# A three-layer interaction network in chunks: pair subtraction on VectorE, another order at the beginning and in the last chunk

## The diff under test

The pair subtraction `low16` moves from GpSimd to VectorE for all groups but the first, and ScalarE's copies of the pairs wait accordingly. At the beginning W1 is loaded right behind b0 and doubled ahead of the other VectorE work, two of the four weight copies go to VectorE, the low part of W1 is made on GpSimd, layer 0 of chunk 1 comes behind A and Q and ahead of P on VectorE and on TensorE, ScalarE's three pair copies of the first group come in chunk 1 behind the casts of A and P, and the loads are issued in another order. In the last chunk VectorE makes the low parts of Q and S, TensorE's order is A, P, C, Q, S, R, and layer 2 of the last eight chunks is split in halves. The output is stored in two halves of columns, each behind its own semaphore, and three of the four last stores are ScalarE's.

```diff
                         copy_rows(c + 8, 0, s_rows)
-                if k == 0 and (i + 1 < NS):
+                if k == 0 and 1 <= i < NS - 1:
...
                     sp.wait_ge(s_r16, i + 1)
+                    sp.wait_ge(s_l16, i + 1)
...
                     spread_hb(c + 1)
-                if c + 3 < NC:
+                if 1 <= c < NC - 3:
...
                     sp.wait_ge(s_rep, 16 * (NC - BUFS))
-                if c + 2 < NC:
+                if 1 <= c < NC - 2:
...
             for half in range(2):
-                copy_rows(0, half, s_first)
+                copy_rows(0, half, s_first[half])
...
                 copy_rows(c, 0, s_top)
-            sp.wait_ge(s_first, 32)
+            sp.wait_ge(s_first[0], 16)
             load_x4(0)
+            sp.wait_ge(s_first[1], 16)
...
             load_pairs(0)
-            for c in range(1, BUFS):
-                copy_rows(c, 1, s_slab)
-            load_hi(0, 0)
...
             load_lo(1, 1)
-            sp.wait_ge(s_wrot, 3)
+            load_hi(0, 0)
+            sp.wait_ge(s_prep, 7)
+            sp.wait_ge(s_w1d, 1)
...
             load_lo(2, 2)
+            load_lo(3, 3)
+            sp.wait_ge(s_p1["R"], 1)
+            load_hi(2, 2)
...
                 copy_rows(c, 0, s_rows)
-            load_lo(3, 3)
+            sp.wait_ge(s_xps, 3)
+            load_x4(3)
...
                 repeat_rows(c)
+            sp.wait_ge(s_p16, 1)
+            sp.wait_ge(s_r16, 1)
+            sp.wait_ge(s_l16, 1)
+            load_pairs(1)
...
             sp.dma_start(z2c[0:last, :], z2rows[0:last, :]).then_inc(s_z2c, 16)
-            sp.wait_ge(s_otc, 5)
-            sp.dma_start(rows[0:last, :, :], outT[0:last, :, :]).then_inc(s_out, 16)
-            sp.dma_start(rows[last:NC, :, 0:O], outT[last:NC, :, 0:O]).then_inc(s_out, 16)
+            half = CB // 2
+            for js, done, count in ((slice(0, half), s_otc, 3), (slice(half, CB), s_otc2, 2)):
+                sp.wait_ge(done, count)
+                sp.dma_start(rows[0:last, js, :], outT[0:last, js, :]).then_inc(s_out, 16)
+                sp.dma_start(rows[last:NC, js, 0:O], outT[last:NC, js, 0:O]).then_inc(s_out, 16)
             sp.wait_ge(s_z2s, NG)
-            for s in range(0, SLABS, 2):
-                store_last(sp, s)
-            sp.wait_ge(s_out, 16 * (2 + SLABS))
+            store_last(sp, 0)
+            sp.wait_ge(s_out, 16 * (4 + SLABS))
...
         def _(pool):
...
                 nc.gpsimd.tensor_tensor(prod16[:, :], xa[:, :], xb[:, :], ALU.mult).then_inc(s_p16, 1)
-            def low16(g):
-                pool.wait_ge(s_h16, g + 1)
+            def low16_first():
+                pool.wait_ge(s_h16, 1)
...
                 if c == 0:
+                    pool.wait_ge(s_wh, 1)
+                    nc.gpsimd.tensor_tensor(w1Tl[:, :, :], w1T32, w1Th[:, :, :].bitcast(F32),
+                                            ALU.subtract).then_inc(s_wl, 1)
...
                     product16(1)
-                low("Q", c)
-                low("S", c)
-                if pairs:
-                    pool.wait_ge(s_lo["S"], c)
-                    low16(i + 1)
-                    pool.wait_ge(s_l16, i + 2)
+                if c < NC - 1:
+                    low("Q", c)
+                    low("S", c)
...
             pool.wait_ge(s_p16, 1)
-            low16(0)
+            low16_first()
...
                     pe.wait_ge(s_p1[n], 1)
-                pe.wait_ge(s_trc, 3 + GORDER.index(FIRST[n] // 4))
+                if n in "PR":
+                    pe.wait_ge(s_trc, 3 + "PR".index(n))
+                else:
+                    pe.wait_ge(s_trd, 1 if n in "AC" else 2)
...
             def layer2_u(e):
                 pe.wait_ge(s_h2, 8 * e + 8)
-                if e < NC // 8 - 1:
-                    pe.wait_ge(s_r0, 8 * e + 10)
-                else:
-                    pe.wait_ge(s_z1r, NC - 1)
+                pe.wait_ge(s_r0, 8 * e + 10)
...
                 for j in range(4):
-                    for half, bank in enumerate((uz, z0 if e < NC // 8 - 1 else z1)):
+                    for half, bank in enumerate((uz, z0)):
...
                                               start=True, stop=True)
+                mm.then_inc(s_u, 1)
+
+            def layer2_u_last(half):
+                pe.wait_ge(s_h2, NC - 1 + half)
+                if half == 0:
+                    pe.wait_ge(s_v, 2 * (NC // 8 - 1))
+                else:
+                    pe.wait_ge(s_z1r, NC - 1)
+                rows = slice(H * half, H * half + H)
+                for j in range(4):
+                    mm = nc.tensor.matmul((uz, z1)[half][Q * j:Q * j + Q, :], w2s[rows, :], h2[rows, j, :],
+                                          start=True, stop=True)
...
             def layer2_sum(g):
...
                     unit32("Q")
+                    layer0(1, 1, 0)
                     unit32("P")
-                    layer0(1, 1, 0)
...
                 unit("C", c)
+                if c == NC - 1:
+                    unit("Q", c)
+                    layer2_u_last(0)
+                    unit("S", c)
+                    unit("R", c, last=True)
+                    return
...
             chunks(step)
-            layer2_u(NC // 8 - 1)
+            layer2_u_last(1)
...
                 mm.then_inc(s_ot, 1)
-            layer2_sum(NG - 1)
+                if m == 1:
+                    layer2_sum(NG - 1)
...
         def _(act):
...
             def second16(g, q):
                 if q == 0:
-                    act.wait_ge(s_l16, g + 1)
+                    act.wait_ge(s_p16, g + 1)
...
                         act.wait_ge(s_z0, g * BUFS)
+                if q == 2:
+                    act.wait_ge(s_l16, g + 1)
...
             def out1(c):
-                act.wait_ge(s_used["S" if c else "R"], c + 1)
+                act.wait_ge(s_used["S" if 0 < c < NC - 1 else "R"], c + 1)
...
                     copy_hb(1)
-                    for q in range(3):
-                        second16(0, q)
...
                     cast("P", 1)
+                    for q in range(3):
+                        second16(0, q)
...
                               b0[H - H * half:O - H * half].rearrange("(o a) -> o a", a=1)).then_inc(s_b0, 16)
+            act.dma_start(w1raw, W1).then_inc(s_w1, 16)
             copy_x(0)
-            act.dma_start(w1raw, W1).then_inc(s_w1, 16)
+            act.wait_ge(s_w1, 16)
+            nc.scalar.copy(doubled(2)[:, :, F:2 * F], w1v(1)).then_inc(s_w1d, 1)
...
             nc.scalar.copy(w16c[:, :, :], bank_tiles("w16")).then_inc(s_trc, 1)
+            for c in range(1, BUFS):
+                dst = rows_of(c, F, 2 * F).rearrange("f (b d) -> f b d", d=D)
+                act.dma_start(dst, x_in[c:c + 1].rearrange("a f b d -> (a f) b d")).then_inc(s_slab, 16)
             round16(0)
-            act.wait_ge(s_w1, 16)
-            nc.scalar.copy(doubled(2)[:, :, F:2 * F], w1v(1)).then_inc(s_w1d, 1)
...
             copy_ha(0, 0)
-            for n, g in enumerate(GORDER):
-                act.wait_ge(s_tr, n + 3)
-                nc.scalar.copy(w1T32[:, 4 * g:4 * g + 4, :], bank_tiles(g)).then_inc(s_trc, 1)
+            act.wait_ge(s_tr, 5)
+            nc.scalar.copy(w1T32[:, 0:4, :], bank_tiles(0)).then_inc(s_trc, 1)
             copy_x(1)
-            act.wait_ge(s_trc, 2 + GROUPS)
+            act.wait_ge(s_tr, 6)
+            nc.scalar.copy(w1T32[:, 4:8, :], bank_tiles(1)).then_inc(s_trc, 1)
+            act.wait_ge(s_trc, 4)
             copy_hb(0)
+            act.wait_ge(s_trd, 2)
...
             act.wait_ge(s_z2s, NG)
-            for s in range(1, SLABS, 2):
+            for s in range(1, SLABS):
...
             last.then_inc(s_wrot, 1)
+            dve.wait_ge(s_w1, 16)
+            for n, r in ((1, 0), (1, 1), (2, 0)):
+                nc.vector.tensor_copy(doubled(n)[:, :, F * r:F * r + F], w1v(n - 1)).then_inc(s_prep, 1)
...
                                     w16c[Q:2 * Q, :, :].bitcast(F32), ALU.subtract).then_inc(s_wl, 1)
-            dve.wait_ge(s_w1, 16)
-            for n, r in ((1, 0), (1, 1), (2, 0)):
-                nc.vector.tensor_copy(doubled(n)[:, :, F * r:F * r + F], w1v(n - 1)).then_inc(s_prep, 1)
...
             last.then_inc(s_wrot, 1)
+            for n, g in enumerate(GORDER[0:2]):
+                dve.wait_ge(s_tr, n + 3)
+                nc.vector.tensor_copy(w1T32[:, 4 * g:4 * g + 4, :], bank_tiles(g)).then_inc(s_trd, 1)
             def layer0(c, k, i):
...
                                         ALU.subtract).then_inc(s_lo[n], 1)
+            def low(n, c):
+                dve.wait_ge(s_hi[n], c)
+                nc.vector.tensor_tensor(prodl[:, tiles(n), :], prod1[:, tiles(n), :],
+                                        prodh[:, tiles(n), :].bitcast(F32), ALU.subtract).then_inc(s_lo[n], 1)
+
+            def low16(g):
+                dve.wait_ge(s_h16, g + 1)
+                half = slice(P // 2, P)
```

(27 more changed lines are left out.)

## What the kernel has to compute

```python
B, F, D = x.shape                      # 2048, 32, 32
h = x
for i, (W, b) in enumerate(zip(Ws, bs)):     # W0 128x1024, W1 128x2048, W2 1x2048
    O, H = W.shape[0], h.shape[1]
    z = relu(einsum('bhd,bmd,ohm->bod', h, x, W.reshape(O, H, F)) + b[None, :, None])
    if i < n_layers - 1:
        h, direct = z[:, :O // 2, :], z[:, O // 2:, :]
    else:
        direct = z
    directs.append(direct)
return sum(concatenate(directs, axis=1), axis=-1)      # 2048 x 129
```

## The kernel as it stood

| what | value |
|---|---|
| time, median of 3 runs | 1956.94 us (1956.2 to 1957.0) |
| the profiled execution, time and span | 1957.78 us, span 1955.0 us |
| busy: TensorE, VectorE, ScalarE, GpSimd | 1917.3 (98%), 1858.5 (95%), 1622.4 (83%), 1850.0 (95%) us |
| the same in 75 to 1915 us (1840 us) | 1834.5, 1778.4, 1557.0, 1795.0 us |
| granted clock | 1.00 |
| chain that ended last | TensorE 55%, GpSimd 34%, VectorE 4%, ScalarE 3% |
| GpSimd's pair subtraction in the chain at 363 us | 1.31 us |
| VectorE's wait for ScalarE ahead of `prodl` of A and C | 58.0 us in all |
| DMA, share of 16 engines (largest queue) | 85.3% |

### Profiler output for the unedited kernel

How to read it: one execution, slowest core, us unless ns; L and a number is a source line. 1 busy time by engine, 2 the same in 40 slices (tenths; PEclk the granted TensorE clock), 3 DMA queues, 4 the chain that set the end, 5 groups by cost and what they waited for, 6 DMA issues and landing times.

```text
span 1955.0 us, 24050 instructions
## 1 busy us (share of the span) xinstructions
PE 1917.3 (98%) x7640; PEld 1372.1 (70%) x7640; DVE 1858.5 (95%) x1340; ACT 1622.4 (83%) x1815; POOL 1850.0 (95%) x583
## 2 busy tenths in 40 slices
PE   5999999999999999999999999999999999999998
PEld 2677767777777777777777777776777777677775
DVE  7999999999999999999999999999999999999996
ACT  4888888888888888888888888888888888888885
POOL 0999999999999999999999999999999999999997
PEclk9999999999999999999999999999999999999999
DMA  9898988889889888888988989898888988889872
GB/s 212 205 210 190 213 196 188 199 198 212 191 195 200 196 206 196 197 203 187 215 193 201 200 182 210 193 209 196 193 199 194 210 189 199 204 189 209 189 173 54
DMA packets 288190, 381.05 MB, mean 195 GB/s; under 512 B 109712, under 2 KB 109968, under 8 KB 287824
## 3 DMA queue, kind: packets, MB, share of 16 engines
q1 hardware_dynamic: 287016, 377.94, 85.3%
q10 hardware_dynamic: 1048, 1.59, 0.3%
HBM read 345.53 MB, written 17.84 MB: 186 GB/s over the span
## 4 chain that ended last, share of the span: by engine, by line
PE 55%; POOL 34%; DVE 4%; ACT 3%; issue 2%; DMA 1%; SPq 0%; POOLq 0%; ACTq 0%; DVEq 0%
PE z L472 37%; POOL prodl L362 32%; PE z L435 15%; DVE prod L769 2%; DVE prod L761 2%; ACT prodh L558 2%; POOL pairA L357 1%; PE z L446 1%; POOL xa L352 1%; ACT prodh L563 1%; PE uz L489 1%; DMA xlo<-x_chunks 0%; DVE prodl L791 0%; PE uz L496 0%; PE z L461 0%
## 5 line engine op out<-in xcount | busy, mean ns | idle before, releaser
L362 POOL TENSOR_TENSOR prodl<-prod,prodh 128x2048 fp32r<-128x2048 f32 x508 | 1768.8, 3521 | 69.0 <-ACT prodh L558 65.5
L558 ACT CAST prodh<-prod 128x2048 fp32r<-128x2048 f32 x508 | 754.2, 1485 | 151.7 <-DVE prod L769 147.2
L472 PE MATMUL z<-prodh,w1Th 128*128 128x512 f32 x2032 | 800.4, 394 | 10.1 <-POOL prodl L362 9.1
L472 PE MATMUL z<-prodl,w1Th 128*128 128x512 f32 x2032 | 791.8, 390 | 0.0
L472 PE MATMUL z<-prodh,w1Tl 128*128 128x512 f32 x2032 | 791.3, 389 | 0.0
L472 PEld LDWEIGHTS z<-prodh,w1Th 128*128 128x128 f32 x2032 | 381.6, 188 | 151.4 <-issue 32.7
L435 PE MATMUL z<-prod,w0T 128*128 128x512 f32 x1024 | 462.8, 595 | 7.9 <-DVE prod L740 7.0
L472 PEld LDWEIGHTS z<-prodh,w1Tl 128*128 128x128 f32 x2032 | 381.5, 188 | 81.0
L472 PEld LDWEIGHTS z<-prodl,w1Th 128*128 128x128 f32 x2032 | 381.6, 188 | 77.1
L791 DVE TENSOR_TENSOR prodl<-dp,prodh 128x1024 fp32r<-128x1024 f32 x254 | 309.9, 1220 | 58.0 <-ACT prodh L563 58.0
L435 PEld LDWEIGHTS z<-prod,w0T 128*128 128x128 f32 x1024 | 194.4, 190 | 205.2 <-issue 195.2
(11 more groups left out here) (81 smaller groups left out, 768.9 us busy)
## 6 DMA issues: line engine op xcount, KB each, us to landing
xlo<-x_chunks SPq DMA_DIRECT2D x512, 256.0 KB, 7.0
xhi<-x_chunks SPq DMA_DIRECT2D x512, 256.0 KB, 4.5
x<-x_chunks SPq DMA_DIRECT2D x512, 64.0 KB, 2.0
hbs<-direct SPq DMA_DIRECT2D x250, 64.0 KB, 2.4
hbs<-direct SPq DMA_DIRECT2D x125, 128.0 KB, 2.5
x_chunks<-in_r_x_dram SPq DMA_DIRECT2D x132, 64.0 KB, 7.7
xa<-x_chunks SPq DMA_DIRECT2D x128, 64.0 KB, 6.1
xb<-x_chunks SPq DMA_DIRECT2D x128, 64.0 KB, 5.8
```

Source lines behind the costliest of these rows:

```text
L362: nc.gpsimd.tensor_tensor(prodl[:, tiles(n), :], prod1[:, tiles(n), :], prodh[:, tiles(n), :].bitcast(F32), ALU.subtract).then_inc(s_lo[n], 1)
L472: mm = nc.tensor.matmul(z, w, p, start=first and t == FIRST[n] and m == 0, stop=last and t == FIRST[n] + COUNT[n] - 1 and m == len(passes) ...
L558: nc.scalar.copy(prodh[:, tiles(n), :], prod1[:, tiles(n), :]).then_inc(s_hi[n], 1)
```

## Timing with the edit

The edit cost 3.1% of the run time.

| what | before | after |
|---|---|---|
| time, median of 3 runs | 1956.94 us | 2017.39 us (2015.54 to 2017.62) |
| ratio, 95% interval | | 1.0307 (1.0284 to 1.0331) |
| span of the profiled execution | 1955.0 us | 2015.6 us |
| chunk 7 starts on TensorE | 145.31 | 150.89 |
| chunk 126 starts on TensorE | 1918.87 | 1978.40 |

The kernel became 60 us slower. By the starts of two chunks (those of chunk 7 are read from the chain, those of chunk 126 from the timeline), 5.6 us of it arise before chunk 7, 53.9 us between chunks 7 and 126, and 1.1 us behind. So the loss is one of the repeated pattern.

What follows compares the result with a forecast made beforehand. The prediction took TensorE to set the time and summed 1956.9 - 10 (steady groups) - 7 (beginning) - 2 (end) = 1938 us. It predicted 1937 us, 1929 to 1947 in 8 of 10 cases.

Steps and rivals of the forecast that it cites:

- TensorE sets the time: Steady stretch: TensorE busy 1834 of 1840 us; eight chunks take 118.75 us for 117.8 us of work.
- The three gains of the prediction: Whole kernel: about 10 us from the groups of eight chunks, 7 us at the beginning, 2 us at the end.
- VectorE gets the subtraction as some 0.7 us: Steady loop: the pair subtraction, 1.3 us on GpSimd, takes VectorE some 0.7 us, mostly while it waits for ScalarE.
- Of the 0.9 us lost per eight chunks 0.7 comes back: Steady stretch: 0.7 of 0.9 us lost while the chain lies on GpSimd returns; 15 groups of eight, about 10 us.
- The beginning gives 7 us: Start: chunk 7 forward by 4 us or more, earlier W1 and load order 0 to 3 more, weight copies cost 0.7.
- The end gives 2 us: Last chunk: Q and S on VectorE leave TensorE 1.3 us less; the tail gains about 1 us in stores.
- The way to the other side: Steady loop: 0.7 us more on VectorE every fourth chunk, 31 times, costs 20 us against 19 gained, ending at 1958 us.

## Looking back

### Why the prediction was wrong

The kernel took 2017.4 us and not 1937, 60 us more than before. The main cause: the pair subtraction moved to VectorE has both sources in SBUF, the memory of tiles that GpSimd reads too, and such an operation did not finish while one of GpSimd's subtractions was running. It took 3.14 us in the median and not 0.7. With this move alone in the kernel before, the time went from 1956.2 to 2016.2 us, the whole loss. One place later in VectorE's order, both sources in SBUF, it took 1.55 us and the kernel 1978.5; at that place with one source in PSUM (the memory that TensorE writes) 0.69 us and the kernel 1953.6. Two sources in SBUF without GpSimd cost nothing: a subtraction of 128 x 1024 elements on VectorE took 3.17 us beside GpSimd in the last chunk, and the next one, of the same kind, 1.21 us when GpSimd had finished. The Trainium skill, "SBUF — State Buffer", section "Who interferes with whom", says that a VectorE instruction with two SBUF inputs contends with a GpSimd instruction that reads SBUF, and that the one which comes second is blocked for the whole of the other's instruction. The traces agree: each of VectorE's pair subtractions with both sources in SBUF, 31 in each of three kernels, ended 0.55 us behind the GpSimd subtraction in which it began, whether 2.6 or 0.9 us of that were left.

Point by point:

- TensorE sets the time, and GpSimd holds it up for a while in every eight chunks. This was read rightly: eight chunks took 118.75 us for 117.8 us of work. The three gains of the prediction add up to 1938 us; its last line has 1937, on which nothing hangs.
- VectorE gets the subtraction as some 0.7 us. This is the step that failed. The prediction names no row for the size. The nearest one before, a subtraction of weights of 32 x 512 elements on VectorE, took 0.68 us, but has a source in PSUM. All of VectorE's steady work in the kernel before has at most one source in SBUF: the products take `ha`, `hb` or `xps`, the subtractions `dp`, and the layer 2 products `uz` or `z`, all from PSUM. GpSimd, busy 95% of the time, did not disturb it: in the steady stretch before, no form of VectorE's two-source operations varies by more than 0.02 us. The moved operation is the first of another kind in the loop. Each takes 2.45 us longer than with a source in PSUM, and the kernel takes 2.0 us longer for each of the 31 (2016.2 against 1953.6 us, though these two also differ by one place in the order; at the same place it is 0.86 us longer and the kernel takes 0.80 us more for each). VectorE, 96.6% busy before, had only 0.5 us of idle time per chunk to absorb it.
- Of the 0.9 us lost per eight chunks 0.7 comes back, 10 us in all. As far as the runs show, this fails even at 0.7 us. With one source in PSUM, one place later, the steady stretch was 2.1 us shorter and not 10. VectorE did take up the 0.69 us mostly in its waits for ScalarE, as forecast (they fell from 57.3 to 34.6 us), but in that kernel's chain VectorE, with the pair subtraction in front of the next chunk's products, has taken GpSimd's place. No run has 0.7 us at the place of the change. With the pairs left on GpSimd the stretch had its old length, 1773 us.
- The beginning gives 7 us. GpSimd did start 6.5 us earlier, but chunk 7 started 5.6 us later. The prediction weighed W1, layer 0 and the casts, and did not follow the loads behind them. SyncE issues in order: the writes of chunks 4 to 7 had moved behind a wait for VectorE's first R, so the second group's pairs landed at 61 us, and GpSimd, also in order, held Q of chunk 1 behind them. TensorE stood 6.4 us, and the 12 products behind that wait took 5.2 us, while the granted clock was at half, where 12 took 2.7 us at the full one. With those writes issued early again (and the pairs on GpSimd) chunk 7 starts at 140.40, 4.9 us ahead of before, and the kernel takes 1953.5 against 1957.0 us: the mechanism was there, hidden behind the new wait.
- The end gives 2 us. It took 1.1 us more. VectorE's subtraction for Q, too, has both sources in SBUF; it took 3.17 us beside GpSimd's R, and TensorE waited 1.3 us for it; the one for S, with GpSimd finished, took 1.21 us. How much of the rest is the new order and how much the split stores was not tried.
- The way to the other side was named, 1958 us, with the full VectorE as its reason: 0.7 us more in every fourth chunk. It had the right engine and, once more, the size of 0.7 us.

### What to carry to other kernels

Before an operation goes from GpSimd to VectorE, look at where its sources lie: with both in SBUF it took nearly its own time on top of what was left of GpSimd's running instruction, here 1.4 to 4.1 us instead of 0.69, and a trace in which the two never disturb each other may only have no such operation. An engine that is busy 97% could not hide 2.5 us more, even once in four chunks: some 2.0 us of each came back as time of the kernel. When a beginning is reordered, follow each in-order queue to the last transfer that the first steady chunks need, not only to the first one that gets faster.

### What the runs showed of the hardware

A VectorE operation held up by GpSimd shows in the trace as a long operation, not as idle time: VectorE counted 97% busy, and no list of waits had the 2.45 us. What gives it away is one form that takes far longer for its elements than the others of its engine. GpSimd's subtraction in progress kept its length (4.61 us for 128 x 2048 elements before and after). The reverse may occur too: at 20.84 in the changed kernel GpSimd's pair subtraction took 2.47 us, instead of the usual 1.30, while VectorE copied weights from SBUF to SBUF (their tiles bear here the names of the buffers that they borrow).

```profile
19.55 2.62 DVE L790 COPY sums<-prod 128x512 f32<-128x512 f32 x4
...
20.84 2.47 POOL L369 TENSOR_TENSOR pairA<-xa,pairA 64x512 fp32r<-64x512 f32 x1 [0.79 <-ACT pairA L631]
```

No run isolates that. A long wait of TensorE also shows in its clock. Of the kernel after, in stretches of 5 us (busy time of PE, PEld, DVE, ACT and POOL, then the granted clock), and two of TensorE's products, one ahead of the wait and one behind:

```profile
50.00:55.00 5.00, 5.00 (x23) 3.87 (x21) 4.34 (x5) 3.47 (x5) 4.52 (x1) 1.00 0.41 100
60.00:65.00 5.00, 0.40 (x1) 0.40 (x2) 0.00 (x0) 2.69 (x4) 4.02 (x3) 0.79 0.81 163
65.00:70.00 5.00, 5.00 (x13) 3.88 (x13) 3.75 (x3) 4.95 (x6) 3.65 (x2) 0.53 1.10 256
```

```profile
57.33 0.39 PE L487 MATMUL z<-prodh,w1Th 128*128 128x512 f32 x1
...
66.05 0.63 PE L487 MATMUL z<-prodh,w1Th 128*128 128x512 f32 x1
```

In the 6.4 us in which TensorE had nothing to do, the granted clock fell to about half, the lower of its two levels (1.2 of 2.4 GHz); 13 products then filled 5 us, where 23 had filled it ahead of the wait.
